# First-layer weights prepared ahead of the routing rounds, and rank sums and second bias accumulated by TensorE at the end

### What does this kernel compute?

```python
x = x + conv_attention(ln_c(x))          # qkv 1x1, 5x5 depthwise, grouped 1x1, linear attention, projection, batch norm
t = to_tokens(x)                         # 2048 tokens x 128 channels
t = t + ffn(ln_t(t))
return from_tokens(t, x)

def ffn(x):                              # E = 8 experts, K = 2 chosen, F = 512
    probs = softmax(x @ W_g)
    top_w, top_idx = top_k(probs, 2)
    h = gelu(einsum('bsh,ehf->bsef', x, w1) + b1)
    expert_out = einsum('bsef,efh->bseh', h, w2) + b2
    sel = take_along_axis(expert_out, top_idx[..., None], axis=2)
    return einsum('bskh,bsk->bsh', sel, top_w)
```

### Which lines change?

Row 0 of w1 is loaded from DRAM onto all partitions (with zeros for partition 0), and GpSimd subtracts it from w1 in the middle of the convolution; the host puts b1 in w1's row 0. w1 is loaded in two halves into the buffer that w2 has left, and its split, as that of w2, is done earlier in the programs of ScalarE and VectorE. `kv_product(0)` is cut in two around `toeplitz(4)`, `kv_product(1)` goes behind `toeplitz(10)`, and GpSimd waits for VectorE's normalised tiles before its first build. The transposed gates of all four chunks are kept; at the end TensorE writes b2 by gates into the eight banks and adds both ranks' rows to it by matmuls with the identity, so that sums on VectorE and GpSimd go away.

```diff
 # sync
-            sp.wait_ge(s_aex, 8)
-            sp.dma_start(w1raw, w1_d).then_inc(s_w1raw, 16)
+            sp.wait_ge(s_fw, 2 * CH)
+            sp.wait_ge(s_kv0t, 2 * CH)
+            for i in range(2):
+                if i:
+                    sp.wait_ge(s_w1s, E // 2)
+                sp.dma_start(row0, w1r_d[0:1, i * NTOK:(i + 1) * NTOK].broadcast_to([P, NTOK])).then_inc(s_row, 16)
+                sp.wait_ge(s_row, 32 * i + 16)
+                zeros = pad_d[0:NT, 0:C].rearrange("t c -> () t c")
+                sp.dma_start(row0[0:1, :].rearrange("p (t c) -> p t c", c=C), zeros).then_inc(s_row, 16)
+                sp.wait_ge(s_wl, (i + 1) * E // 2)
+                a = slice(i * E // 2 * F, (i + 1) * E // 2 * F)
+                sp.dma_start(wraw[:, a], w1_d[:, a]).then_inc(s_w1raw[i], 16)
             sp.wait_ge(s_tz, 12)
-            sp.dma_start(b1raw, b1_d).then_inc(s_b1raw, 16)
-            sp.dma_start(frow, frow_d).then_inc(s_b1raw, 16)
 # gpsimd
+            def w1_less_row(k):
+                pool.wait_ge(s_row, 32 * (2 * k // E + 1))
+                pool.wait_ge(s_w1raw[2 * k // E], 16)
+                a = slice(k * F, (k + 1) * F)
+                nc.gpsimd.tensor_tensor(wraw[:, a], wraw[:, a], row0[:, k % 4 * F:(k % 4 + 1) * F], ALU.subtract).then_inc(s_w1s, 1)
+            pool.wait_ge(s_xn[0], 2)
             toeplitz(0, 0, GG // 4)
...
             toeplitz(4)
+            for k in range(E // 2):
+                w1_less_row(k)
             toeplitz(5)
+            for k in range(E // 2, E):
+                w1_less_row(k)
...
-            for c in range(1, PC, 2):
-                pool.wait_ge(s_yb[c * CH // PC], 16 * K)
-                sum_ranks(nc.gpsimd, c).then_inc(s_ysum[1], 1)
 # scalar
+            for k in range(E):
+                w2_hi(k)
             kv1_out(0)
             for k in range(E // 2):
-                w2_hi(k)
+                w1_hi(k)
             kv1_out(1)
             root(slice(NT, SC), s_bnr, 1, s_bnd)
             for k in range(E // 2, E):
-                w2_hi(k)
-            act.wait_ge(s_b1raw, 32)
-            copy(b1hi, b1raw, S).then_inc(s_b1p, 1)
+                w1_hi(k)
...
-                if c:
-                    w1_hi(2 * c - 2)
-                    w1_hi(2 * c - 1)
-            w1_hi(E - 2)
-            w1_hi(E - 1)
 # vector
             back1(4)
+            for k in range(E // 2):
+                w2_lo(k)
             back1(5)
+            for k in range(E // 2, E):
+                w2_lo(k)
...
             norm0(3)
             for k in range(E // 2):
-                w2_lo(k)
+                w1_lo(k)
...
             back1(10)
             for k in range(E // 2, E):
-                w2_lo(k)
+                w1_lo(k)
             back1(11)
             back2(2)
...
-                else:
-                    w1_lo(2 * c - 2)
-                    w1_lo(2 * c - 1)
...
-            for c in range(CH):
-                dve.wait_ge(s_bx, c + 1)
-                a = slice(c * CN, (c + 1) * CN)
-                v.tensor_tensor(x2[:, a], ps[2 + c % 2], x2[:, a], ALU.add).then_inc(s_xb, 1)
...
-            for c in range(0, PC, 2):
-                dve.wait_ge(s_yb[c * CH // PC], 16 * K)
-                sum_ranks(v, c).then_inc(s_ysum[0], 1)
...
+            for c in range(PC):
+                result(c)
 # tensor
-            kv_product(0)
+            kv_product(0, (0, 1))
             toeplitz(4)
+            kv_product(0, (2, 3))
             toeplitz(5)
...
             kv1(1)
+            toeplitz(10)
             kv_product(1)
-            toeplitz(10)
             toeplitz(11)
...
-                if c:
-                    w1_less_row(2 * c - 2)
-                    w1_less_row(2 * c - 1)
-            w1_less_row(E - 2)
-            w1_less_row(E - 1)
...
-                if c:
-                    b2_by_gates(c - 1)
-            b2_by_gates(CH - 1)
...
+            pe.wait_ge(s_b2s, 1)
+            pe.wait_ge(s_fxl, TILES)
+            pe.wait_ge(s_ge1, TILES)
+            pe.wait_ge(s_y, TILES)
             for c in range(PC):
-                pe.wait_ge(s_ysum[c % 2], c // 2 + 1)
+                mm_(ps[c][:, 0:PN], b2s[0:E, :], gt[:, c * PN:(c + 1) * PN], start=True, stop=False)
+            for c in range(PC):
+                pe.wait_ge(s_yb[c * CH // PC], 16 * K)
                 for i in range(PN // P):
                     a = c * PN + i * P
-                    ins = nc.tensor.transpose(ps[c][:, i * P:(i + 1) * P], yb[0][:, a:a + P], ident)
+                    for r in range(K):
+                        ins = mm_(ps[c][:, i * P:(i + 1) * P], yb[r][:, a:a + P], ident, start=False, stop=(i, r) == (PN // P - 1, K - 1))
                 ins.then_inc(s_yt, 1)
```

More of the change, by code:

```diff
@@ L63 @@
 UN = 1.0 / (S * S)
-_W = [("ident", P), ("lessrow", P), ("ones", P), ("hm", P), ("hm8", HEADS),
+_W = [("ident", P), ("ones", P), ("hm", P), ("hm8", HEADS),
       ("iota", E), ("ebase", E + 1), ("jt", TAB), ("ids", 2 * NT)]
@@ L83, in constants @@
     put("ident", np.eye(P))
-    put("lessrow", S * np.eye(P) * (p[:, None] > 0) - S * (p[:, None] == 0) * (p[None, :] > 0))
     put("ones", 1.0)
@@ L99, in half_constants @@
     return np.concatenate([p[:, None] < p[None, :], np.ones((P, P), bool)], 1).astype(np.float16)
[L102 to L106, removed]
 def padding():
@@ L113, in padding, with build @@
     return a
-def build(nc, cst_d, half_d, frow_d, pad_d, x_tok, x_ch, wq_d, band_d, pw_d, wproj_d, bn_d, wg_d, w1_d, b1_d, w2_d, b2_d, out_d):
+def build(nc, cst_d, half_d, pad_d, x_tok, x_ch, wq_d, band_d, pw_d, wproj_d, bn_d, wg_d, w1_d, w1r_d, w2_d, b2_d, out_d):
     rows_d = nc.dram_tensor("expert_rows", [DUMMY + SPARE * P, ROW], F32, kind="Internal").ap()
@@ L159, in build @@
         w2v = w2p[:].rearrange("p (k s h) -> p k s h", s=2, h=C)
-        w2raw = sb("w2raw", E * F)
+        wraw = sb("wraw", E * F)
         b2s = sb("b2s", C)
@@ L171, in build @@
         ar_kv.again()
-        w1raw = ar_kv(E * F)
+        gt = ar_kv(NTOK)[0:E]
         rt = sb("rt", 512 + K * NT * E)
@@ L189, in build @@
         qf = [ar_qf(NTOK) for _ in range(2)]
+        row0 = qf[1]
         ar_qf.again()
@@ L208, in build @@
         otc = [ar_x(CN) for _ in range(2)]
-        b1raw, b1hi, b1lo = (ar_x(F, dt)[0:E] for dt in (F32, F16, F16))
-        frow = ar_x(E * P, F16)[0:E]
         BW = GG * KS * WW
         bandf = [sb(f"bandf{i}", BW) for i in range(2)]
-        gt = bandf[0][0:E, 0:2 * CN]
         aex = [sb("aex0", B * NW)[:], bandf[1][:, 0:B * NW]]
@@ L264, in build @@
         s_band = [sem(f"band_loaded{i}") for i in range(2)]
-        s_w1raw, s_w2raw, s_b1raw, s_b1p = sem("w1_loaded"), sem("w2_loaded"), sem("b1_loaded"), sem("b1_parts")
+        s_w1raw, s_w2raw = [sem(f"w1_loaded{i}") for i in range(2)], sem("w2_loaded")
+        s_row, s_w1s = sem("row0_spread"), sem("w1_less_row0")
         s_fill = sem("rows_filled")
-        s_wproj, s_w1x, s_wh, s_wl = sem("wproj_loaded"), sem("w1_less_first_row"), sem("w_hi"), sem("w_lo")
-        s_b2s, s_gm, s_gt, s_gc, s_bx, s_xb = (sem(n) for n in ("b2_scaled", "gates_by_expert", "gates_transposed", "gates_copied", "b2_by_gates", "x2_with_b2"))
+        s_wproj, s_wh, s_wl = sem("wproj_loaded"), sem("w_hi"), sem("w_lo")
+        s_b2s, s_gm, s_gt, s_gc = (sem(n) for n in ("b2_scaled", "gates_by_expert", "gates_transposed", "gates_copied"))
         s_pads = sem("pads_zero")
@@ L292, in build @@
         s_yb = [sem(f"y_loaded{c}") for c in range(CH)]
-        s_ysum = [sem("y_summed_by_vector"), sem("y_summed_by_pool")]
         s_yt, s_res, s_out = sem("y_transposed"), sem("result_ready"), sem("out_stored")
@@ L314, in load_results @@
                 engine.dma_start(dst, src).then_inc(s_yb[c], 16)
-        def sum_ranks(engine, c):
-            a = slice(c * PN, (c + 1) * PN)
-            return engine.tensor_tensor(yb[0][:, a], yb[0][:, a], yb[1][:, a], ALU.add)
         def toeplitz_part(engine, h, g0, g1):
@@ L352, in _ @@
             sp.dma_start(bandf[0][:], band_d[:, 2 * BW:3 * BW]).then_inc(s_band[0], 16)
-            sp.dma_start(w2raw[:], w2_d).then_inc(s_w2raw, 16)
-            sp.wait_ge(s_aex, 8)
-            sp.dma_start(w1raw, w1_d).then_inc(s_w1raw, 16)
+            sp.dma_start(wraw[:], w2_d).then_inc(s_w2raw, 16)
+            sp.wait_ge(s_fw, 2 * CH)
[10 more added lines that the diff above has]
+                sp.dma_start(wraw[:, a], w1_d[:, a]).then_inc(s_w1raw[i], 16)
             sp.wait_ge(s_tz, 12)
-            sp.dma_start(b1raw, b1_d).then_inc(s_b1raw, 16)
-            sp.dma_start(frow, frow_d).then_inc(s_b1raw, 16)
             sp.dma_start(tri_ones, half_d).then_inc(s_half, 16)
@@ L525, in w2_hi @@
                     act.wait_ge(s_w2raw, 16)
-                copy(w2v[:, k * FB:(k + 1) * FB, 0], w2raw[:, k * F:(k + 1) * F].rearrange("p (k h) -> p k h", h=C), S).then_inc(s_wh, 1)
```

(53 more changed lines are left out.)

### What does the profiler show before the change?

The page is one execution under the profiler, slowest core; times in us unless marked ns, Lnnn a source line. Parts: engine busy times, 40 slices in busy tenths (PEclk is TensorE's granted clock), DMA queues, the critical chain, the costliest instruction groups (busy, mean ns, idle before and its releaser), DMA issues.

```text
span 288.6 us, 5833 instructions
## 1 busy us (share of the span) xinstructions
PE 220.9 (77%) x1877; PEld 174.1 (60%) x1877; DVE 187.1 (65%) x541; ACT 109.0 (38%) x242; POOL 138.8 (48%) x173
## 2 busy tenths in 40 slices
PE   0659999699999895974927497965999689699242
PEld 0335979699999895852504021324999688699220
DVE  3999999793376877698072548122897677677132
ACT  2454080003200224277253461203776567567100
POOL 2499400854976000017755536010488776677531
PEclk9959999989999997898685555555899999999855
DMA  6800350300000080001110101371666667662193
GB/s 191 319 0 1 129 254 8 140 0 3 0 3 0 3 291 14 2 0 55 47 48 28 46 18 57 89 244 35 201 215 219 212 206 247 202 227 94 45 320 112
DMA packets 21692, 31.23 MB, mean 108 GB/s; under 512 B 3336, under 2 KB 13968, under 8 KB 21264
## 3 DMA queue, kind: packets, MB, share of 16 engines
q1 hardware_dynamic: 17136, 24.08, 24.9%
q0 software_dynamic: 2272, 4.69, 4.9%
q10 hardware_dynamic: 2256, 2.10, 2.2%
HBM read 14.90 MB, written 6.73 MB: 75 GB/s over the span
## 4 chain that ended last, share of the span: by engine, by line
PE 55%; DVE 14%; SPq 9%; DMA 7%; issue 7%; ACT 3%; POOL 1%; ACTq 1%; POOLq 0%
PE ps L1062 19%; PE ps L1015 6%; PE ps L1205 5%; SPq L396 4%; PE ps L1032 4%; SPq L371 3%; PE ps L1215 3%; PE ps L1089 2%; SPq L394 2%; PE ps L1207 2%; DMA ar_qf<-rank_rows 2%; DMA ar_t<-expert_rows 2%; PE ps L1295 2%; PE ps L1115 2%; DMA ar_ln<-in_x_tok 1%
## 5 line engine op out<-in xcount | busy, mean ns | idle before, releaser
L329 POOL TENSOR_TENSOR ar_t<-bandf,pwt 128x640 f32<-128x640 f32 (+1 forms) x48 | 50.5, 1091 | 37.9 <-PE ps L1062 29.0
L439 POOL DMA_INDIRECT expert_rows<-ar_t,rt x32 | 31.1, 971 | 57.6 <-ACT ar_t L584 49.1
L1062 PEld LDWEIGHTS ps<-ar_x,ar_t 128*128 128x128 f32 x480 | 55.1, 193 | 1.2 <-issue 1.2
L1062 PE MATMUL ps<-ar_x,ar_t 128*128 128x128 f32 (+2 forms) x480 | 55.7, 276 | 0.0
L452 POOL DMA_INDIRECT rank_rows<-ar_t x39 | 38.5, 987 | 27.2 <-ACT ar_t L477 17.2
L1015 PE MATMUL ps<-ar_ln 128*128 128x128 f16 x468 | 34.4, 226 | 0.3 <-DVE ar_ln L968 0.3
L1015 PEld LDWEIGHTS ps<-ar_ln 128*128 128x128 f16 x468 | 31.1, 102 | 1.1 <-DVE ar_ln L968 0.7
L477 ACT ACTIVATE ar_kv<-ps 128x512 f32<-128x512 f32 x16 | 8.7, 597 | 54.7 <-PE ps L1077 45.7
L976 DVE SCALAR_TENSOR_TENSOR ar_t<-ar_t 128x512 f16<-128x512 f32 x39 | 27.0, 693 | 1.3
L477 ACT ACTIVATE ar_t<-ps 128x512 f32<-128x512 f32 x39 | 23.3, 597 | 9.9 <-PE ps L1015 9.5
L1295 PE MATMUL ps<-w2p,ar_t 128*128 x312 | 26.1, 221 | 0.0
(11 more groups left out here) (143 smaller groups left out, 374.2 us busy)
## 6 DMA issues: line engine op xcount, KB each, us to landing
ar_ln<-w1p SPq DMA_DIRECT2D x39, 256.0 KB
ar_t<-expert_rows SPq DMA_DIRECT2D x39, 65.0 KB
w2raw<-in_w SPq DMA_DIRECT2D x1, 2048.0 KB, 8.4
ar_kv<-in_w SPq DMA_DIRECT2D x1, 2048.0 KB, 8.1
bandf<-in_band SPq DMA_DIRECT2D x3, 640.0 KB, 7.3
ar_ln<-in_x_tok SPq DMA_DIRECT2D x4, 256.0 KB, 4.2
ar_u<-in_x_ch ACTq DMA_DIRECT2D x1, 1024.0 KB, 4.9
ar_qf<-rank_rows SPq DMA_DIRECT2D x4, 256.0 KB, 4.9
```

Of the source, the lines that this page charges most:

```text
L329: ins = engine.tensor_tensor(out[:, o, g0:g1], band, w.unsqueeze(2).unsqueeze(3).broadcast_to(shape), ALU.mult)
L439: pool.indirect_dma_start(rows_d, bass.IndirectOffsetOnAxis(ap=posu[:, r * NT + t:r * NT + t + 1], axis=0), rr[r][:, t, :], None).then_inc ...
L1062: ins = mm_(out[:, :, y0:y1], th[h % 2][:, at:at + P], xpv[ty][:, :, g, y0 + dy:y1 + dy], start=dy == 2, stop=dy == 1)
```

### How fast was the old version?

| what | value |
|---|---|
| median of 3 runs | 292.88 us (290.36 to 293.7) |
| profiled execution, own time / span | 290.42 / 288.6 us |
| busy: PE, DVE, ACT, POOL | 77%, 65%, 38%, 48% |
| routing rounds: start of statistics on VectorE | 122.06, 130.43, 146.98, 163.21 us |
| tables of tiles ready, about | 178 us |
| first FFN transpose | 197.93 us |
| granted TensorE clock 163 to 198 us / 198 to 215 / 215 to 270 | 0.50 / 0.84 / 1.00 |
| last result scatter issued / first sum of ranks / last sum begins | 270.58 / 276.88 / 281.53 us |
| granted clock 270 to 289 us | 0.55 |

### What was expected?

Bound in turn by VectorE's routing chain, GpSimd's scatters and SyncE's queue: 292.9 - 24 (routing to FFN) - 3 (ahead of routing) + 3 (tail) = 269 us, range 263 to 277.

### Faster or slower?

Faster: a run takes 7.2% less time than it did.

| | before | after |
|---|---|---|
| median | 291.62 us (4 runs) | 268.56 us (4 runs) |
| ratio to before, 95% interval | | 0.9276 [0.9184, 0.9367] |
| the same pair with more rounds | 291.35 us (11 runs) | 267.67 us (6 runs), 0.9222 [0.9174, 0.9270] |
| profiled execution, own time / span | 290.42 / 288.6 us | 269.15 / 267.4 us |

A forecast was written before the change was run, and what follows sets the result against it.

The forecast's parts named there:

- this wait: Routing: third chunk's tokens turned at 136.9 us, statistics only at 146.98, behind w1 work; freed rounds at 8.4 us each.
- What the saving doesn't keep: Routing's end: GpSimd's 32 scatters, one per 1.27 us, need 40.5 us from 128.75, ending at 169.3 instead of 179.6.
- 24 us read off TensorE's start: FFN start: first transpose near 174 us against 197.9, counted as 24 us less.
- b2's products: Between routing and FFN: the second bias's 512-column products are gone; gates and table reads fit before the first FFN transpose.
- Ahead of routing: Before routing: up to 5 us gained, some perhaps taken back by w1's load, subtract and split; 3 us counted.
- Both gains that were named: Ahead of routing: later GpSimd no longer slows VectorE's normalising, and a Toeplitz group fills the mask wait; up to 5 us.
- The tail: Kernel's end: 32 f32 identity matmuls replace 16 transposes, less two sums; 3 us lost.
- The matmul price: Tail: an f32 identity matmul costs 0.23 us at full clock, about 0.45 at half; 7 to 14 us of work.
- The way to the other side: w1's second half delays channel turn and rounds some 20 us, tail at half clock (8 us): about 297 us; slower 0.03.

### Why was the prediction right in its sum, and which of its steps missed?

**The main cause.** The gain comes from taking w1's preparation out of the routing rounds. With that part of the change alone (the new order ahead of routing in it, b2 and the sum of the ranks as in the kernel before) the kernel took 267.07 us against 290.33 (ratio 0.9199 [0.9168, 0.9231]), as much as the whole change (0.9222 [0.9174, 0.9270]). In the kernel before, two experts' w1 matmuls, a copy by ScalarE and a low half by VectorE stood between a chunk's tokens and its statistics: transposed from 136.92 us, read at 146.98. In the kernel after these times are 134.83 and 135.52. From the first to the fourth chunk's statistics it takes 22.5 us instead of 41.2, and the fourth start at 143.03 instead of 163.21 us. The prediction named this wait, and the rounds took 7.5 us each where it had 8.4.

**What the saving doesn't keep: right.** The prediction said that GpSimd's 32 row scatters, one per 1.27 us, would become the bound: 20.2 us are gained at the fourth statistics, but only 11.8 us at the last scatter (178.67 to 166.83). The first tile load still comes 18.9 us earlier, since in the kernel before it went out 9.6 us after the last scatter, behind SyncE's pads and weights, and now 2.5 us after it. Eight scatters added to the kernel after took it to 278.39 us, 9.8 and 10.7 us above the two medians that it has (268.56, and 267.67 over more executions); eight times 1.26 us is 10.1. So it is the scatters that the tile loads wait for there: the gates, the tables, the padding rows and TensorE are ready before they have landed.

**The step that missed: 24 us read off TensorE's start.** The prediction compared the first FFN transpose, 174 against 197.9 us, and took the difference as gained for the end; with its 3 us from ahead of routing that is 171 us, 27 less. The start itself came as forecast, at 171.26 us (169.36 in a second profile of the same kernel), 26.7 us (28.6) earlier. But the FFN's last result scatter came only 22.2 us (25.0) earlier. In the kernel before TensorE began 9.7 us after the first tile load went out, with six tiles ready; in the kernel after it begins 1.9 us after it and then waits for tiles that SyncE loads. The waits of TensorE's transposes in the FFN (us in total, times, longest), first the kernel after from 170 us on, then the one before from 198 us on:

```profile
PE ps L1214 <- DMA ar_t<-expert_rows: 24.7, 12, 13.9
```

```profile
PE ps L1263 <- DMA ar_t<-expert_rows: 6.8, 8, 1.3
```

Without the 13.9 us ahead of the first tile the kernel after waits 10.8 us for tiles where the one before waits 6.8. Closer to what the end gains is the first tile load (18.9 us earlier, 20.8 in the second profile); the time from there to the last result scatter was 82.4 us before and 79.0 (78.1) after.

**b2's products: the prediction named their going as one reason why TensorE is ready in time, and did not ask what it would be worth with w1 gone.** Taking them out of the path and leaving w1 in the rounds gained 5.3 us (285.04 against 290.33 us, ratio 0.9829): TensorE then meets the first tile at 189.57 instead of 197.93 us, and SyncE's second group of reloads starts 10.4 instead of 13.2 us after the first. With w1 out of the rounds they end at 164.2 us beside the scatters and cost nothing: the kernel with them still in the middle and the old tail took 267.07 us. Two gains that alone are 8.0% and 1.7% are 7.8% together, since the scatters' series covers what the second one removes: that is read from the trace, and the runs show only that the second part then adds nothing.

**Ahead of routing: 3 us counted, 0.8 to 3.4 us found.** In the profile of the kernel after shown above the first statistics start at 120.56 us instead of 122.06, 1.5 us earlier. But executions differ by as much: the second profile of the same kernel has them at 118.69, the kernel with the w1 part alone, which runs the same program up to there, at 119.26, and the kernel before with only b2 and the sum of the ranks moved to the end at 121.38. So whether the 3 us were too large isn't shown. Both gains that were named exist: TensorE's first convolution matmuls start at 23.95 instead of 26.69 us, and a convolution group fills the wait for the masks. VectorE gives part of it back, how much isn't measured. Four low halves of w2, which took 2.49 us where GpSimd was idle, take 5.73 us beside GpSimd's products; the kernel after, VectorE and GpSimd in the same stretch:

```profile
61.73 12.57 POOL L313 TENSOR_TENSOR ar_t<-bandf,pwt 128x640 f32<-128x640 f32 x8 [2.65 <-PE ps L1041]
...
64.09 5.73 DVE L733 SCALAR_TENSOR_TENSOR w2p<-wraw,w2p 128x512 f16<-128x512 f32 x4
```

and the kernel before, where GpSimd had ended its products at 91 us:

```profile
94.12 2.49 DVE L740 SCALAR_TENSOR_TENSOR w2p<-w2raw,w2p 128x512 f16<-128x512 f32 x4
```

The Trainium skill, "SBUF — State Buffer", section "Who interferes with whom", says that a VectorE instruction with two SBUF inputs contends with a GpSimd instruction that reads SBUF. The trace agrees: 1.43 us each against 0.62. The last channel turn, whose end the rounds wait for, starts at 109.50 us after (107.95 in the second profile) and 109.58 before. Moving w1's last low halves behind it let it start at 105.87 us, but the first statistics came at 120.11, between those of the two profiles (268.14 us, no difference that can be told): the same 2.5 us of VectorE's work then stand behind the turn.

**The tail: 3 us lost were counted, 0.1 to 1.3 measured.** From the last result scatter to the end the kernel after takes 19.0 and 19.2 us in its two profiles, and three other kernels with the new tail 18.2, 18.2 and 18.6; the kernel before takes 18.0, and the w1 part alone, with the old tail, 17.95. The matmul price was right: the 32 f32 identity matmuls take 9.8 us from 254.72 in the first profile, inside its 7 to 14, partly at half clock, and the last result is added 16.2 us after the last result scatter instead of 12.7, 3.5 us later. What was left out is the stores. In the kernel before, the last four are issued within 1.8 us (282.27 to 284.07), and the span ends 5.3 us after VectorE's last result has begun; in the kernel after the last four take 3.0 us (262.36 to 265.37), spaced by the matmuls, and that distance is 2.8 us. So 2.5 us come back. The distance was 5.3 us with the old tail in the kernel with the w1 part alone too, and 2.7 to 2.8 us in every kernel where TensorE sums the ranks that was read.

**Why 269 us came out all the same.** Up to the first FFN transpose the prediction had -27 us (-24 and -3), nothing for a longer FFN, and +3 for the tail: -24. The profiled executions give -26.7, +4.5 and +1.0, together -21.2; with the second profile of the kernel after they give -28.6, +3.6 and +1.2, together -23.8. The medians differ by 23.1 and 23.7 us. So the mechanism up to the FFN was right, and the sum came out by luck behind it: the 3.6 to 4.5 us left out for the FFN meet about 2 us too many for the tail and, in the second profile, 1.6 us more gained ahead of the FFN. The start of the sum was off as well: 292.9 us is a median of three runs, and eleven more gave 291.35. The way to the other side that it named, w1's second half so late that the turn waits 20 us, didn't come: the last high halves end at 105.1 us and the turn starts as before.

### What carries over to other kernels?

Take work out of a serial round by what the next step waits for, then ask which engine's series runs on beside the rounds: it can be the new bound, and its pitch times its count tells how early the next stage can begin. Where a stage waits for its loads, measure a gain at the first load rather than at the first matmul: here TensorE, starting late with full buffers, made up 3.6 to 4.5 us of its delay. Gains of two parts of a change need not add up: one can lie in the shadow of what the other leaves as the bound. And profile a kernel twice before a term of 1 or 2 us is called right or wrong: two executions of the kernel after differed by 1.9 us at its first statistics.

### What did the runs show of the hardware that was not expected?

- TensorE's granted clock fell while it was working. In the kernel after, b2's products run from 247.41 to 252.46 us; busy time and clock in the stretches around them (columns: stretch; us, then busy time and instructions of PE, PEld, DVE, ACT, POOL; granted clock; DMA share; GB/s):

```profile
244.00:248.00 4.00, 3.39 (x36) 2.71 (x34) 1.56 (x3) 1.56 (x4) 3.23 (x5) 1.00 0.15 49
248.00:250.00 2.00, 2.00 (x10) 1.70 (x9) 0.00 (x0) 0.00 (x0) 1.06 (x2) 0.89 0.14 47
250.00:252.00 2.00, 2.00 (x6) 1.34 (x5) 0.00 (x0) 0.00 (x0) 0.00 (x0) 0.50 0.10 31
```

  From 250 to 252 us TensorE is busy all the time with f32 products over 8 rows, and the clock is 0.50, 1.2 GHz. The identity matmuls that follow at 254.72 begin at that clock. The kernel before with only b2 and the sum of the ranks moved to the end shows the same: 0.61 from 264 to 266 us and 0.50 from 266 to 268 us, TensorE busy through both stretches.
- The end came 5.3 us after the last result had begun where the last four stores were issued in 1.8 us (the kernel before), and 2.8 us after it where they took 3.0 us (the kernel after). The w1 part alone, with the old tail, has 5.3 us too, and four more profiles with the new tail 2.7 to 2.8. That the spacing is the cause was not tried by itself.
- GpSimd's subtractions of w1 took longer with VectorE's low halves beside them as well: four 128x512 ones took 5.00 us from 75.29 us on, beside VectorE's small operations on PSUM, and 6.33 us from 91.82 on, beside four low halves of w1, which took 6.01 us themselves.
